# Attention with the value matmuls of two rounds side by side, and column scores three rounds ahead

### What is the reference?

```python
def _L0_attn_ref(x, ln_w, ln_b, wq, wk, wv, wo):
    y = _layernorm(x, ln_w, ln_b)
    q = jnp.einsum('bsd,hde->bhse', y, wq)
    k = jnp.einsum('bsd,hde->bhse', y, wk)
    v = jnp.einsum('bsd,hde->bhse', y, wv)
    scores = jnp.einsum('bhse,bhte->bhst', q, k) / math.sqrt(HEAD)
    scores = scores + causal
    weights = jax.nn.softmax(scores, axis=-1)
    attn = jnp.einsum('bhst,bhte->bshe', weights, v)
    ...
    return out + x
...
x = x + _L0_attn_ref(_layernorm(x), ...)
x = x + _L0_ffn_ref(_layernorm(x), ...)
```

### What was edited?

PV of rounds k and k + 1 is issued together ahead of the column scores at each even k, and not at all at odd k. The column scores (and the exponentials and masks that follow them) run three rounds ahead in place of two. `spread` weighs the places of the row scores by the new order.

```diff
-AHEAD = 2
+AHEAD = 3
...
         nxt = rounds[(k + AHEAD) % n_rounds][3]
         for h in range(HG):
-            pv = rounds[(k + 1) % n_rounds if h == HG - 1 else k][3]
+            at = k + 1 if h == HG - 1 else k
+            pv = rounds[at % n_rounds][3] + rounds[(at + 1) % n_rounds][3] if at % 2 == 0 else 0
             cost.append(nxt + pv * SHARES[h])
...
                     for k in range(NR):
-                        values(b, g, k)
+                        if k % 2 == 0:
+                            values(b, g, k)
+                            values(b, g, k + 1)
                         for h in range(HG):
                             r = k + AHEAD
                             if r < NR:
```

### What does the profiler show before the change?

How to read it: one execution, slowest core, us unless ns; L and a number is a source line. 1 busy time by engine, 2 the same in 40 slices (tenths; PEclk the granted TensorE clock), 3 DMA queues, 4 the chain that set the end, 5 groups by cost and what they waited for, 6 DMA issues and landing times. The chain is left out here.

```text
span 822.5 us, 16398 instructions
## 1 busy us (share of the span) xinstructions
PE 690.5 (84%) x4324; PEld 317.9 (39%) x4324; DVE 549.6 (67%) x1766; ACT 460.6 (56%) x1002; POOL 223.7 (27%) x329
## 2 busy tenths in 40 slices
PE   0744397999999989999979999999987879968984
PEld 0522022333333333333323333333323856845763
DVE  3998397888888868888868888888600758211222
ACT  1454003777777747767757777767875545334430
POOL 8557000122121121121121221221222001761454
PEclk9966555999999989999999999999998859997997
DMA  6233522010210110211210101100081500433530
GB/s 112 78 142 132 177 85 85 24 52 26 68 52 27 67 59 18 72 36 38 72 41 36 61 23 61 63 11 2 2 210 35 124 1 19 155 134 123 148 105 22
DMA packets 65323, 57.50 MB, mean 70 GB/s; under 512 B 31569, under 2 KB 58962, under 8 KB 62928
## 3 DMA queue, kind: packets, MB, share of 16 engines
q1 hardware_dynamic: 54080, 48.08, 19.1%
q0 software_dynamic: 2560, 6.03, 2.0%
q10 hardware_dynamic: 8592, 2.30, 1.3%
HBM read 34.65 MB, written 21.64 MB: 68 GB/s over the span
## 5 line engine op out<-in xcount | busy, mean ns | idle before, releaser
L818 ACT ACTIVATE probs<-psum 128x512 f32<-128x512 f32 (+3 forms) x768 | 323.5, 499 | 148.1 <-PE psum L728 144.8
L707 PE MATMUL psum<-KS,QS 72*128 72x512 bf16 (+3 forms) x768 | 245.6, 350 | 36.2 <-PEq L293 22.2
L872 DVE CUSTOM_DVE_ANT_0 psum<-psum,causal 128x128 f32<-128x128 f32 (+3 forms) x512 | 246.2, 504 | 39.5 <-PE psum L707 38.3
L728 PE MATMUL psum<-QS,KS 128*128 128x512 bf16 (+3 forms) x768 | 235.3, 334 | 9.4 <-ACT probs L818 5.2
L876 DVE TENSOR_REDUCE firstmax<-psum 128x1 f32<-128x512 f32 x256 | 176.0, 687 | 52.6 <-PE psum L707 52.1
L743 PE MATMUL psum<-probs,VS 128*32 128x512 f32 (+3 forms) x1536 | 166.8, 506 | 8.1 <-issue 7.4
L685 POOL TENSOR_SCALAR_AFFINE_SELECT probs<-probs 128x512 f32<-128x512 f32 x128 | 81.2, 634 | 320.5 <-ACT probs L818 320.5
L728 PEld LDWEIGHTS psum<-QS,KS 128*128 128x128 bf16 x768 | 73.1, 98 | 190.6 <-ACT probs L818 135.9
L707 PEld LDWEIGHTS psum<-KS,QS 72*128 72x128 bf16 x768 | 74.7, 99 | 132.4 <-DVE rowmax L872 43.2
L872 DVE DVE_READ_ACCUMULATOR2_ANT rowmax<- 128x1 f32 x512 | 72.1, 141 | 0.6
L1237 POOL DMA_INDIRECT sorted_rows<-rowbuf,slot x32 | 31.5, 985 | 69.3 <-DVE slot L1460 59.9
(11 more groups left out here) (160 smaller groups left out, 612.2 us busy)
## 6 DMA issues: line engine op xcount, KB each, us to landing
QS<-q_parts SPq DMA_DIRECT2D x48, 192.0 KB
KS<-k_parts SPq DMA_DIRECT2D x48, 192.0 KB
sorted_rows<-empty SPq DMA_DIRECT2D x1, 4112.0 KB, 17.9
w_s<-in_L_ffn_w_dram SPq DMA_DIRECT2D x16, 256.0 KB, 4.4
VS<-v_columns SPq DMA_DIRECT2D x16, 236.0 KB
q_parts<-parts SPq DMA_DIRECT2D x8, 384.0 KB, 2.6
k_parts<-parts SPq DMA_DIRECT2D x8, 384.0 KB, 3.3
v_columns<-vwin SPq DMA_DIRECT2D x8, 334.0 KB, 3.7
```

Source lines behind the costliest of these rows:

```text
L707: pe.matmul(rows[buf][:, 0:w], QS[0:STACK, g, h, qt * P:(qt + 1) * P], KS[0:STACK, g, h, c * 512:c * 512 + w], start=True, stop=True).then ...
L728: pe.matmul(cols[c % COLS][:, 0:n], KS[:, g, h, kt * P:(kt + 1) * P], QS[:, g, h, q0:q0 + n], start=True, stop=True).then_inc(s_cols, 1)
L818: act.activation(probs[:, r % 4, h, 0:n], cols[(r * HG + h) % COLS][:, 0:n], ACT.Exp).then_inc(s_exp, 1)
L872: dve.tensor_tensor_reduce(tile, tile, causal[:, 512 - n:], 1.0, MASKED, ALU.add, ALU.max, rowmax[:, w, qt, h:h + 1]).then_inc(s_max, 1)
```

### What were the times without the change?

| | |
|---|---|
| time, median of 3 runs | 822.22 us (821.97 to 825.09) |
| the profiled execution | 824.7 us, span 822.5 us |
| TensorE matmul busy | 690.5 us (84%) |
| VectorE busy | 549.6 us (67%) |
| ScalarE busy | 460.6 us (56%) |
| GpSimd busy | 223.7 us (27%) |

### What was expected?

The prediction took attention's TensorE, VectorE and ScalarE to be tied by TensorE's fixed order and three banks per kind of score. 22 us more VectorE idling less 6 us regained by TensorE gave +16 us, 838 us, between 804 and 858.

### Faster or slower?

The edit cost 7.5% of the run time.

| | before | after |
|---|---|---|
| time, median of 4 runs | 823.24 us (821.97 to 825.09) | 885.9 us (882.79 to 889.39) |
| the profiled execution, its span | 824.7 us, 822.5 us | 883.95 us, 881.8 us |
| one step of attention, median of fifteen | 30.5 us | 34.3 us |
| TensorE busy | 690.5 us | 699.6 us |
| VectorE busy | 549.6 us | 549.5 us |

The ratio is 1.0754 (95% interval 1.0725 to 1.0782). The engines do the same work, and each step is 3.8 us longer: 16 steps make 61 us, nearly the whole difference. (A step is taken from one copy of the row maxima, L834 before and L837 after, to the next; 16 steps have 15 such distances.)

A forecast was written before the change was run, and what follows sets the result against it.

The forecast's parts named there:

- VectorE runs dry behind a PV: In attention, VectorE waited 62 us of 400 us for row scores, much of it behind a PV; three banks barely suffice.
- Two batches together cost 0.35 us more in each of four wide pairs: VectorE's idling behind two batches of PV, 0.5 + 0.85 us instead of twice 0.5; 22 us over 16 steps.
- the saved switches: TensorE changes once less between PV and scores per pair; estimated 0.2 us each, 96 of them, 19 us at most.
- the prediction's VectorE term: Extra VectorE idling while TensorE is away for both batches: 0.35 us per wide pair, 22 us in all.
- The sum is +16 us, 838 us: Whole kernel: 22 us more VectorE idling less 6 us that TensorE gets back.
- laid right behind: Row scores placed directly after the double PV, part of the case in which the whole 19 us come off.
- TensorE gets back part of the saved switches: In attention, TensorE regains perhaps a third of its 19 us, since it then waits for VectorE at full banks.
- The strongest way to the other side: TensorE is the true limit, queued row and exponential tiles cover the double PV: near 803 us; chance of faster 0.36.

### Why the direction was right and the size was not

The main cause of the 62 us is where the new weights of `spread` put the row scores (which TensorE makes for VectorE) among the column scores (which it makes for ScalarE): they come first, behind the double PV (two batches of the matmuls with the values). There TensorE stops at its three full row banks (the PSUM banks for row scores), and ScalarE starves behind it. With the old weights put back alone the kernel took 849.7 us instead of 885.9, and with the same row scores of each pair laid evenly it took 844.7 us. The double PV is not needed for it: with PV one round at a time the new weights cost 34.2 us (866.4 against 832.2 us).

- *VectorE runs dry behind a PV, and three banks barely carry it.* Right. Before, nearly all of the 4.2 us that VectorE idled for TensorE in a step were first waits behind a PV.
- *Two batches together cost 0.35 us more in each of four wide pairs, 22 us, less 6 us for the saved switches: 16 us.* Near in size for the pairing itself, partly by luck. Against the same order with one round's PV at a time (three rounds ahead, old weights, 832.2 us) the pairs took 849.7 us, 17.5 us more. VectorE's idling rose by 1.4 us a step, four times 0.35, but the step by 0.95 us only. And VectorE is not all of it: in the last step, which makes no row scores, the pairs still took 23.64 us against 21.59 us with the lookahead alone, of which the prediction's VectorE term knows nothing. With the two batches issued two heads apart the kernel took 839.4 us, so TensorE's absence in one go is the larger part; 7 us are unexplained. The 0.2 us for a saved switch does not follow from the rows given for it. From a PV's start to the load of the next column score took 1.00 us for one batch of 512 columns and 1.86 us for two, so a pair saves 0.14 us of TensorE's time, 13 us in all 96 and not 19.
- *The sum is +16 us, 838 us.* This step failed, because the sum counted one of the three things that change, the pairing. The lookahead (column scores three rounds ahead in place of two) was given none and costs 8.4 us (832.2 against 823.8 us, with the row scores moved only as far as `spread` follows the lookahead), 3.4 us of it in the first step. The weights were given none either, and appeared only on the credit side, where row scores "laid right behind" the pair were to keep VectorE busy. They cost 36.2 us (885.9 against 849.7 us). 8.4, 17.5 and 36.2 make the 62 us. So slower was right mostly for another reason than the one given: the pairing is 17.5 us of it.
- *TensorE gets back part of the saved switches, as it then waits for VectorE at the full banks.* The wait was foreseen and its price was not. While TensorE stands at a full row bank, the column score behind it in the fixed order does not come: ScalarE's waits that don't follow a PV rose from 0.4 to 4.4 us a step (1.3 us of these for the transposes of the row maxima, which stand among these row scores). Later VectorE waited for TensorE, which stood before ScalarE; VectorE's waits that don't follow a PV rose from 0.1 to 2.1 us. The Trainium skill (PSUM — Partial Sum Buffer, Engine vs sequencer instructions) says that matmuls start and complete in program order; the trace agrees: TensorE stood 0.85 us ahead of a fourth row score while ScalarE idled 0.96 us for the column score behind it.
- *The strongest way to the other side, 803 us, if the queued tiles cover the double PV.* They don't: VectorE idled 1.53 and ScalarE 1.83 us behind a pair of rounds 512 wide. Even where row scores lie evenly the pairs stay 12.5 us above the lookahead alone (844.7 against 832.2 us).

What could have been seen ahead of the run, though not its price, is the list that `spread` returns, the row scores behind each head. By the new weights round 4 has six row scores and the transposes of the maxima behind its first three heads, and round 7 none behind its first two; before, it was five for round 4's first three heads, and two for round 7's first two.

### What carries over to other kernels?

When one engine feeds two consumers in one fixed order, its order is a schedule for all three: a run of work for one consumer longer than its free buffers can stop the other one too. A formula that places work by weights is a change of its own when its input changes; print the order that it gives before and after, and price it apart from the change that it came with. A batch that keeps the feeder away longer than the buffers last makes the consumers idle each time (here it lengthened a step by 0.95 us), and refilling one consumer at once behind it did not give that back here.

### What did the runs show of the hardware?

Every fourth step, where the kernel's loop over sequences turns, TensorE stood still: 3.45 and 3.92 us before, 4.25 and 3.65 us after, put down to "issue". The Trainium skill (Runtime: NRT & Kernel Launch, Instruction fetch mechanics) says that a taken branch to code that is not at hand has to wait for a transfer of that code; the place of these pauses agrees, though no row names the transfer as what ended them. The windows of the kernel after show what follows: the pair of rounds 0 and 1 behind the pause ran at a granted clock of 0.50, the lower level of 1.2 GHz, and took 3.21 us, where the same pair took 1.71 us in a step without the pause (at 180.74 us, clock 1.00). The larger pair of rounds 4 and 5, at 1.00 (2.4 GHz), took 1.93 us. (Columns: stretch and its length, busy time and instructions of TensorE, its loads, VectorE, ScalarE and GpSimd, granted clock, DMA share, GB/s.)

```profile
322.30:325.50 3.20, 3.11 (x16) 0.61 (x16) 0.00 (x0) 0.00 (x0) 0.00 (x0) 0.50 0.57 141
...
403.30:405.20 1.90, 1.90 (x17) 0.43 (x17) 1.05 (x6) 0.54 (x2) 0.89 (x4) 1.00 0.23 91
```

So a double batch right behind a pause was paid at the lower clock throughout: 1.5 us more at each of the two turns after. Before, the single batches there took 1.94 and 1.21 us against 1.07. Over the two turns the difference between the kernels is some 2 us, not the 62.
